# A router stage rebuilt around its dense product, with the last stage's weight quantisation moved into the second attention

**Profiler page.** How to read it: one execution, slowest core, us unless ns; L and a number is a source line. 1 busy time by engine, 2 the same in 40 slices (tenths; PEclk the granted TensorE clock), 3 DMA queues, 4 the chain that set the end, 5 groups by cost and what they waited for, 6 DMA issues and landing times. The chain is left out here.

```text
span 971.4 us, 19365 instructions
## 1 busy us (share of the span) xinstructions
PE 889.2 (92%) x6022; PEld 821.9 (85%) x6022; DVE 770.3 (79%) x1610; ACT 545.2 (56%) x1861; POOL 430.6 (44%) x339
## 2 busy tenths in 40 slices
PE   7889999999999958885789999999977899999997
PEld 5789899999999957773679999999966788888896
DVE  3678787687777837999877777787876999999996
ACT  2587788787888812224245555555553545554542
POOL 3243344343233354766443434434444555455543
PEclk9999999999999979897999999999999999999999
DMA  9400100100000041000000000000000000000001
GB/s 303 115 1 2 27 1 2 27 2 1 1 2 1 1 132 33 0 0 7 10 2 0 0 0 0 0 0 0 1 1 1 7 22 16 22 16 22 17 22 33
DMA packets 30133, 20.66 MB, mean 21 GB/s; under 512 B 15052, under 2 KB 28796, under 8 KB 30076
## 3 DMA queue, kind: packets, MB, share of 16 engines
q1 hardware_dynamic: 30076, 19.96, 7.0%
HBM read 15.37 MB, written 4.19 MB: 20 GB/s over the span
## 5 line engine op out<-in xcount | busy, mean ns | idle before, releaser
L598 ACT ACTIVATE sx<-sx,mn 128x77 f32<-128x77 f32 x512 | 176.4, 353 | 14.5 <-DVE mn L715 14.5
L409 POOL TENSOR_TENSOR sx<-sx,rs 128x1232 f32<-128x1232 f32 x32 | 72.1, 2252 | 114.7 <-DVE rs L722 114.7
L598 ACT ACTIVATION_READ_ACCUMULATOR sx<-sx,mn 128x1 f32 x512 | 99.4, 194 | 0.0
L1412 POOL TENSOR_TENSOR q_out<-q_grid,q_scale 128x960 f32<-128x960 f32 (+2 forms) x37 | 59.5, 1609 | 80.8 <-DVE q_grid L1399 80.8
L1615 ACT ACTIVATE c_sx<-c_sx,factor 128x1232 f32<-128x1232 f32 x32 | 42.4, 1326 | 75.8 <-POOL c_sx L1464 75.8
L126 PE MATMUL d_ps_g<-wgu_high,xqT_high 128*128 128x512 f32 (+1 forms) x192 | 76.1, 396 | 9.4 <-DVE xqT_low L1790 9.3
L525 PE MATMUL a_ps_y<-VO_high,pT_high 128*128 128x256 f32 x320 | 82.7, 297 | 0.4 <-ACT pT_high L588 0.4
L1464 POOL TENSOR_TENSOR c_sx<-c_sx,c_mn 128x1232 f32<-128x1232 f32 x32 | 72.1, 2252 | 19.9 <-DVE c_mn L1689 19.9
L1365 POOL TENSOR_TENSOR q_v<-q_in,q_inv 128x960 f32<-128x960 f32 (+2 forms) x37 | 59.5, 1607 | 44.4 <-DVE q_inv L1358 44.4
L525 PE MATMUL a_ps_y<-VO_low,pT_high 128*128 128x256 f32 x320 | 78.3, 283 | 0.0
L1544 PE MATMUL c_ps_o<-VB,c_pT 128*128 (+4 forms) x640 | 74.3, 272 | 0.9 <-DVE c_onT_low L1671 0.9
(11 more groups left out here) (228 smaller groups left out, 2752.4 us busy)
## 6 DMA issues: line engine op xcount, KB each, us to landing
X<-in_x SPq DMA_DIRECT2D x4, 1024.0 KB, 9.1
out<-X SPq DMA_DIRECT2D x32, 128.0 KB, 1.7
wnat<-in_ffn_gu SPq DMA_DIRECT2D x1, 1408.0 KB, 8.2
mask<-in_mask_a SPq DMA_DIRECT2D x4, 308.0 KB, 5.3
mask<-in_mask_c SPq DMA_DIRECT2D x4, 308.0 KB, 6.1
X<-in_L_WkT SPq DMA_DIRECT2D x2, 512.0 KB, 5.0
X<-in_L_WvT SPq DMA_DIRECT2D x2, 512.0 KB, 9.4
Wq<-in_L_Wq SPq DMA_DIRECT2D x1, 1024.0 KB, 9.0
```

What stands on the lines that cost most here:

```text
L409: nc.gpsimd.tensor_tensor(by_head(sx[:, t % 2, :]), by_head(sx[:, t % 2, :]), rs[:].unsqueeze(2).to_broadcast([P, H, NK]), ALU.mult).then_ ...
L598: op = nc.scalar.activation(s, s, ACT.Exp, bias=mn[:, k:k + 1], scale=-1.0, accum_out=sm[:, k:k + 1])
L1412: nc.gpsimd.tensor_tensor(blocks(span(i, qout[u][:, HALF:])), blocks(span(i, grid[:])), spread(span(i, scale[u][:])), ALU.mult).then_inc(q ...
```

**Old kernel.**

| what | value |
|---|---|
| time, median of 3 runs | 976.5 us (971.01 to 977.05) |
| the profiled execution's own time | 973.41 us |
| its span | 971.4 us |
| busy, PE | 889.2 us, 92% |
| busy, DVE | 770.3 us, 79% |
| busy, ACT | 545.2 us, 56% |
| busy, POOL | 430.6 us, 44% |

**Reference program.**

```python
def _L0_ffn_ref(x, base_W, base_b, shared_A, shared_B, routed_A, routed_B, router_W, router_b):   # E, R, K = 6, 16, 2
    base_out = einsum('bsi,oi->bso', x, base_W) + base_b
    shared_out = einsum('bsr,or->bso', einsum('bsi,ri->bsr', x, shared_A), shared_B)
    gate = softmax(einsum('bsi,ei->bse', x, router_W) + router_b)
    topk_w, topk_i = top_k(gate, K)
    sparse_w = sum(one_hot(topk_i, E) * topk_w[..., None], axis=-2)
    sparse_w = sparse_w / (sum(sparse_w, axis=-1, keepdims=True) + 1e-06)
    h = einsum('bsi,eri->bser', x, routed_A)
    routed_out = einsum('bseo,bse->bso', einsum('bser,eor->bseo', h, routed_B), sparse_w)
    return base_out + shared_out + routed_out

def _L1_ffn_ref(x, w_gate, w_up, w_down):          # fp4_linear quantises x and w in blocks of 16 to the FP4 grid
    return fp4_linear(silu(fp4_linear(x, w_gate)) * fp4_linear(x, w_up), w_down)

x = x + _L0_xattn_ref(_layernorm(x), ctx, ...)     # 16 heads, 77 keys
x = x + _L0_ffn_ref(_layernorm(x), ...)
x = x + _L1_xattn_ref(_layernorm(x), ctx, ctx, ...)
x = x + _L1_ffn_ref(_layernorm(x), w_gate, w_up, w_down)
```

**Modification.** The weight loads of the router stage start in the first attention, into a tile that is kept (`work`). In the stage, ScalarE normalises; the base bias is a 113th row of the rank-up weights, against a row of ones; the 16 pairs are unrolled; features are multiplied ahead of the dense product and have a semaphore of their own; the routing is done in three parts of 6, 5 and 5 pairs, the first two between the dense additions; all rank-up products come behind the last dense product (`UP_AT = PAIR`, so `EARLY_UPS` is 0), a pair each, over three banks. The quantisation, turning and splitting of the last stage's weights move into the second attention, in 17 units, one for each two tiles. In the last stage, the SiLU waits for the gate's columns only. The weights come as one array of another order. The core of the diff:

```diff
+                    sp.wait_ge(m_done, B * NM)
+                    sp.dma_start(WB, d["ffn0_in"].rearrange("(c p) n -> p c n", p=P)).then_inc(ld_b, 16)
+                    sp.dma_start(rB, d["ffn0_rb"].partition_broadcast(P)).then_inc(ld_b, 16)
+                    sp.dma_start(up, d["ffn0_up"]).then_inc(ld_b, 16)
...
+            def up_bank(k):
+                if k < EARLY_UPS:
+                    return ps_w[1][:]
+                n = (k - EARLY_UPS) % 3
+                return ps_w[1][:] if n == 2 else ps_d[:, n * BANK:(n + 1) * BANK]
+            def hidden_bank(k):
+                return (ps_w[0] if k <= EARLY_UPS else ps_x[k % 2])[0:LR + 1, 0:2 * P]
...
                             pe.wait_ge(x_done, j - 1)
                             pe.wait_ge(hl_out, j - 1)
-                        for o, w, n0 in ((ps_d[:, u * BANK:(u + 1) * BANK], D, 0), (ps_l[u][:, 0:2 * (LR + EXP)], LR + EXP, D)):
+                        for o, w, n0 in ((ps_l[u][:, 0:2 * (LR + EXP)], LR + EXP, D), (ps_d[:, u * BANK:(u + 1) * BANK], D, 0)):
                             for n in range(2):
                                 for c in range(DC):
                                     mm = nc.tensor.matmul(o[:, n * w:(n + 1) * w], xnT2[u][:, n, c, :], WB[:, c, n0:n0 + w],
                                                           start=(c == 0), stop=(c == DC - 1))
-                        mm.then_inc(b_done, 1)
...
+                    def hidden(k):
+                        if k == 0:
+                            pe.wait_ge(vn_out, 2)
+                        elif k <= EARLY_UPS:
+                            pe.wait_ge(hT_out, k)
+                        else:
+                            pe.wait_ge(hT_out, k - 1)
+                        pe.wait_ge(scaled, part_of(k) + 1)
+                        for n in range(2):
+                            mm = nc.tensor.transpose(hidden_bank(k)[:, n * P:(n + 1) * P], hl[:, 2 * k + n, 0:LR + 1], ident[:])
                         mm.then_inc(hT_done, 1)
-                    pe.wait_ge(wq_done, PAIR // 2)
-                    hidden(0)
-                    for g in range(T // G):
-                        if g + 1 < T // G:
-                            hidden(g + 1)
-                        if g >= 2:
-                            pe.wait_ge(z_done, 2 * (g - 1))
-                        pe.wait_ge(hT_out, g + 1)
-                        for n in range(G):
-                            o = ps_u[g % 2][n // 2][:, n % 2 * D:(n % 2 + 1) * D]
-                            mm = nc.tensor.matmul(o, hT[g % 2][:, n, :], up[:], start=True, stop=True)
+                    def up_product(k):
+                        pe.wait_ge(hT_out, k + 1)
+                        if 1 <= k < EARLY_UPS:
+                            pe.wait_ge(z_done, k)
+                        elif k in (EARLY_UPS, EARLY_UPS + 1):
+                            pe.wait_ge(x_done, PAIR)
+                        elif k > 2:
+                            pe.wait_ge(z_done, k - 2)
+                        for n in range(2):
+                            mm = nc.tensor.matmul(up_bank(k)[:, n * D:(n + 1) * D], hT[k % 2][:, n, :], up, start=True, stop=True)
                         mm.then_inc(y_done, 1)
-                        if NGU + g < len(moves):
-                            move(NGU + g)
+                    transpose_pair(0, 0)
+                    transpose_pair(1, 1)
+                    pe.wait_ge(ld_b, LD_B)
+                    for j in range(PAIR):
+                        if j + 2 < PAIR:
+                            transpose_pair(j + 2, j % 2)
+                        product_pair(j, j % 2)
+                        if j == 1:
+                            keys()
+                        if j == 3:
+                            out_row()
+                        if j in (4, 5):
+                            value_rows(j - 4)
+                        if j >= UP_AT - 1:
+                            hidden(j - UP_AT + 1)
+                        if j >= UP_AT:
+                            up_product(j - UP_AT)
+                    for k in range(EARLY_UPS, PAIR):
+                        late = k + 1 == PARTS[-1][0]
+                        if k + 1 < PAIR and not late:
+                            hidden(k + 1)
+                        up_product(k)
+                        if late:
+                            hidden(k + 1)
...
                     def front(j, u):
+                        if j == 0:
+                            act.wait_ge(shift_b, 1)
+                        if 2 * j == MOST.stop:
+                            act.wait_ge(shift_b, 2)
+                        if j >= 2:
+                            act.wait_ge(xT_done, j - 1)
+                        for n in range(2):
+                            t = 2 * j + n
+                            op = nc.scalar.activation(xn2[u][:, n, :], X[:, t, :], ACT.Identity, bias=shift[:, t:t + 1],
+                                                      scale=rstd[:, t:t + 1])
+                        op.then_inc(xn_ready, 1)
...
-                    def scaled_piece(i):
-                        if later(i):
-                            dve.wait_ge(wq_done, i)
...
-                    def rounded_piece(i):
-                        dve.wait_ge(big_done, i + 1)
-                        nc.vector.scalar_tensor_tensor(out=piece(i), in0=big[:], scalar=1.5 * ROUND, in1=piece(i),
-                                                       op0=ALU.max, op1=ALU.add).then_inc(sum_done, 1)
-                        dve.wait_ge(sum_done, i + 1)
-                        nc.vector.scalar_tensor_tensor(out=big[:], in0=big[:], scalar=1.5 * ROUND, in1=piece(i),
-                                                       op0=ALU.max, op1=ALU.subtract, reverse1=True).then_inc(grid_done, 1)
...
+                    def ranks(k):
+                        dve.wait_ge(y_done, k + 1)
+                        x = X[:, 2 * k:2 * k + 2, :]
+                        nc.vector.tensor_tensor(x, x, up_bank(k).rearrange("p (n w) -> p n w", n=2), ALU.add).then_inc(z_done, 1)
...
+                    for j in range(PAIR):
+                        if j > UP_AT:
+                            ranks(j - UP_AT - 1)
+                        dense(j, j % 2)
...
+                        for n in range(len(PARTS) - 1):
+                            if j == ROUTE_AT[n]:
+                                shifted_logits(n)
+                            if j == ROUTE_AT[n] + 1:
+                                first_expert(n)
+                            if j == ROUTE_AT[n] + 2:
+                                second_expert(n)
+                        if j > UP_AT:
+                            statistics(j - UP_AT - 1)
+                    n = len(PARTS) - 1
+                    shifted_logits(n)
+                    ranks(0)
+                    first_expert(n)
+                    ranks(1)
+                    ranks(2)
+                    second_expert(n)
+                    for k in range(PAIR):
+                        if k >= 3:
+                            ranks(k)
+                        if 2 * k < MOST.stop:
+                            statistics(k)
+                        if 2 * k == FIRST_C.stop:
+                            dve.wait_ge(stats_b, k)
                             fold_stats(dve, folds["c"], 0, FIRST_C)
...
+                        def divide_weights(k):
+                            pool.wait_ge(w_below_done, k + 1)
+                            nc.gpsimd.tensor_tensor(blocks(piece(k)), blocks(piece(k)), spread(w_inv(k)), ALU.mult).then_inc(w_v_done, 1)
+                        def rescale_weights(k):
+                            pool.wait_ge(w_grid_done, k + 1)
+                            if later(k):
+                                pool.wait_ge(turned_done, k)
+                            nc.gpsimd.tensor_tensor(blocks(w_q(0, piece_len(k))), blocks(w_big(k)), spread(w_scale(k)),
+                                                    ALU.mult).then_inc(wq_done, 1)
+                        def low_weights(k):
+                            rows = HALF if is_tile(k, UNITS) else P
+                            pool.wait_ge(whole_out, k + 1)
+                            nc.gpsimd.tensor_tensor(unit(wff[1], k)[0:rows, :], w_whole[0:rows, :], unit(wff[0], k)[0:rows, :],
+                                                    ALU.subtract).then_inc(low_done, 1)
...
+                        def turn_weights(k):
+                            rows, n = (HALF, HALF) if is_tile(k, UNITS) else (P, P)
+                            ps = ps_p[0] if is_tile(k, UNITS) else ps_w
+                            pe.wait_ge(wq_done, UNITS if is_tile(k, UNITS) else k + 1)
+                            if is_tile(k, UNITS):
+                                pe.wait_ge(pT_out, 3 * T)
+                            else:
+                                pe.wait_ge(x_done, 2 * k + 1)
+                            for c in range(DC):
```

(118 more changed lines are left out.)

473 lines of the change are left out of this document (224 added, 249 removed).

**Effect.** New time over old: 0.9724, so faster.

The change makes the kernel faster: 949.0 us median, 945.8 us the lowest, against 975.7 us; the ratio of the runs is 0.9724, 95% interval 0.9663 to 0.9785. One of the four runs behind the median took 1486 us in a slow state; the ratio leaves it out, and the median of the other three is 946.0 us. The profiled execution has a span of 943.8 us against 971.4.

A forecast was written before the change was run, and what follows sets the result against it. VectorE, not TensorE, was taken to bound the router stage. From 976.5 us: minus 33 there, plus 4 transposes and plus 6 waits in the second attention, minus 1 for SiLU, about 952 us; range 932 to 969.

The forecast's parts named there:

- the two main parts: Router stage minus 33 us; second attention plus 4 us of transposes and plus 6 us of waits.
- What bounded the router stage: Router stage, 126.8 us: VectorE sets its length, with normalisation, adds and weight quantisation; TensorE is busy only 56 us.
- The new length of the stage: Router stage: 4 us to start, 62 of TensorE, about 28 of VectorE tail; 94 us in place of 127.
- The term of TensorE: Router stage: 62 us of TensorE, 56 from the profile rows and 6 estimated for transposes and small products.
- The tail: Router stage's VectorE end, about 28 us: rank adds 10, statistics 8, third routing part with some scaling about 10.
- What comes back in the second attention: Second attention: added transposes cost TensorE about 4 us, waits from a fuller VectorE 6 us.
- The second term: Second attention: VectorE above 90% busy makes TensorE wait sometimes, 0.2 us a tile, 6 us.
- A gain from the earlier SiLU: Last stage: the earlier SiLU may save 1 to 2 us; entered in the sum as minus 1.
- The way it could have gone wrong: Second attention: evacuations and shared half-bank delay the out product 1.5 us in 32 tiles, about 991 us; slower: chance 0.05.

**Why the prediction was right.**

The prediction was 952 us; the kernel takes 949.0. The direction and the two main parts are as forecast, and their sizes miss in ways that partly cancel: the router stage lost 37.0 us in place of 33, 7.3 us came back in the second attention in place of 10, and 3.4 us of other losses were not in the forecast. Point by point:

**What bounded the router stage: right, and the main cause.** The forecast said that VectorE, not TensorE, set the length of the router stage, because it quantised the last stage's weights between the pairs. VectorE was busy for 110.3 of 127.9 us there. With that work alone left out of the kernel before, the stage took 104.9 us and the kernel 953.0 against 975.5 us beside it: the weights' work accounts for 23.0 of the 37.0 us that the stage lost. All of it lies in the loop over the pairs, which fell from 75.8 to 51.5 us and then ran at TensorE's rate, a pair every 3.05 us without a gap.

What remains is 14.0 us: 4.4 less before the first product and 15.1 less behind the last dense addition, against 5.5 more in the loop, where the kernel after has 4.3 us of products for the next layer's values and output row that came behind the loop before. Undone one at a time in the kernel after, the pieces are worth 9.4 us for routing in parts between the dense additions (stage 100.3 us in place of 90.9), 6.0 us for the normalisation on ScalarE (96.9) and 5.7 us for the early load of the router's weights (96.5, with a wait of 6.0 us for the load). These overlap and don't add up. The rank-up products stood behind the dense ones in both kernels; with six of them put among the dense products the stage took 96.2 us, 5.4 more. Putting the bias into the rank-up weights and unrolling the pairs were not measured by themselves.

The Trainium skill, Perfetto Trace Analysis, section "Optimization Strategy", says that a kernel whose most-contended engine changes over time may gain from interleaving those regimes. The traces agree: the weights' work went from a stage where VectorE was 86% busy to one where TensorE set the pace and VectorE had 47 of 223 us free, and 23.0 us went for 7.3 that came back (the 7.3 include the weights' transposes, the 23.0 don't).

**The new length of the stage: right in kind, a little long.** The forecast was 94 us from VectorE's first operation to its last rank add: 4 to start, 62 of TensorE, 28 of VectorE. It is 89.7 us (350.8 to 440.5): 4.7 until the first feature product at 355.5, 57.0 until the last dense addition at 412.5, and 28.0 behind it. The term of TensorE was mis-sized by 5 us, by two errors of opposite sign. I took 56 us of product time from rows of a stage with a granted clock of 0.85; the same products are busy for 48.3 us at 0.96. The 6 us that I put for transposes, small products and the like are 8.7. A pair takes 3.06 us at the full clock. The tail came out at its 28 us as 16 rank adds (10.8 us busy), statistics of 24 tiles (8.8) and 8.4 for the rest, against 10, 8 and 10.

**What comes back in the second attention: right in kind, 7.3 us in place of 10.** The forecast was 4 us of TensorE for the added transposes and 6 us of waits caused by VectorE's fuller schedule. With the quantisation left out there and the transposes kept, the 31 periods took 226.8 us, against 223.3 before and 230.6 after: 3.5 us for the transposes and their evacuations, 3.8 us for the quantisation on all engines. The second term was mis-sized, and the share of VectorE's time beside it rests on a misread period: I took 6.4 us for a tile, and it is 7.20 before and 7.44 after. VectorE got 0.7 us a tile more, not 1, and went from 79% to 86% of its time, not above 90%. In the middle of the stage TensorE shows 0.3 us of gaps in 23 periods, and the quantisation costs 0.07 us a period, not 0.2; half of its 3.8 us lies in the first and the last few periods.

**A gain from the earlier SiLU: not seen, about 1 us.** The last stage took 237.0 us against 236.3, so the 1 to 2 us do not show. TensorE is busy for 219.9 of 237.0 us there, as before (219.7 of 236.3). The step was not undone by itself, and the same code of the last stage took 235.8 to 237.1 us in six traces, so a gain under 1 us can't be excluded.

**What the forecast left out: 3.4 us.** The start of the second attention took 1.0 us more and the change to the last stage 2.4 us more. For the second, the kernel before with its weights' quantisation left out is nearly as slow there (25.3 us, against 25.9 after) with that stretch unchanged, and the granted clock was 0.73, against 0.85 before and 0.74 after. At nearly the same clock the two differ by 0.5 us, so most of the 2.4 goes with the clock and little with the last weight unit, which now stands there; in four more traces of the kernel after's code the stretch took 26.7 to 28.2 us at 0.57 to 0.68. The two were not separated by a run. The first attention's end at 350.0 us in place of 352.1 is no effect that I can put down to the change: in the six experiments it ended between 348.6 and 352.0.

**The way it could have gone wrong.** That the transposes' evacuation into the shared half bank would cost 1.5 us in each tile didn't happen: the whole period grew by 0.24 us.

**What to carry to other kernels.**

Read the limit of each stage by itself: work that belongs to no stage, such as preparing a later stage's weights, goes where the engine that it loads has slack, and the price there is what TensorE loses, 7.3 us here, not the engine time moved. Then look behind the loop: a serial chain of small operations costs its full length there (9.4 us) and nothing between the steps of a loop that another engine sets. Early products that depend on that chain pull its waits into the loop, so moving work forward pays only where its inputs are long ready. And size matmul terms at the clock that the new stage will have, not at the one of the rows.

**What the runs showed of the hardware.**

VectorE's normalisation (a tensor_scalar with input and output in SBUF) took 0.72 us a pair of tiles while GpSimd was idle and 1.69 to 2.68 us beside GpSimd's tensor_tensor operations. An addition of PSUM into X stayed at 0.67 to 0.69 us in both cases, and the same normalisation on ScalarE at 1.07 to 1.09 us, here beside GpSimd's work and then with GpSimd idle:

```profile
371.72 1.08 ACT L1050 ACTIVATE xn<-X,shift,rstd 128x256 f32<-128x256 f32 x2
...
381.50 1.08 ACT L1050 ACTIVATE xn<-X,shift,rstd 128x256 f32<-128x256 f32 x2
```

GpSimd in the same trace:

```profile
370.94 1.22 POOL L894 TENSOR_TENSOR KB_low<-c_kT,own_k 128x616 fp32r<-128x616 f32 x1
372.11 1.23 POOL L894 TENSOR_TENSOR KB_high<-c_kT_high,own_k 128x616 fp32r<-128x616 f32 x1
...
379.33 1.22 POOL L894 TENSOR_TENSOR KB_high<-c_kT_high,own_k 128x616 fp32r<-128x616 f32 x1 [2.26 <-PE b_ps_d L955]
380.51 0.73 POOL L927 TENSOR_TENSOR crow<-crow,c_bo 128x256 f32<-128x256 f32 x1
384.12 1.22 POOL L894 TENSOR_TENSOR KB_low<-c_kT,own_k 128x616 fp32r<-128x616 f32 x1 [2.87 <-PE b_ps_d L955]
```

The Trainium skill, SBUF — State Buffer, section "Who interferes with whom", says that tensor_scalar can enter the modes of VectorE that take the port pair shared with GpSimd, whereupon one of the two blocks for the other's whole instruction, and that ScalarE never waits on anyone. The traces agree that the one lengthens beside GpSimd and the other doesn't, with the numbers above; that the block lasts for the other's whole instruction is not shown by itself. So GpSimd's work, 74.3 us of busy time in the stage before against 33.4 after, lengthened operations on which VectorE's pace rested. How much of the stage that was is not measured; with the quantisation alone left out the loop kept TensorE's rate in spite of it.

The granted clock of a short stretch differs between executions in which that stretch has the same code. In the change to the last stage it was 0.85 in the kernel before and 0.73 in the same with the quantisation left out of the router stage; with the kernel after's code it was between 0.57 and 0.74 in five kernels. There TensorE has gaps of 1 to 2 us before the first products of the last stage. In the kernel after, all 12 of its first products over 512 columns ran at the lower level, 1.2 GHz (granted clock 0.50), from 700.0 us on, the first with 0.80 us and the others with 0.63:

```profile
704.02 0.63 PE L126 MATMUL d_ps_g<-wff_high,xqT_high 128*128 128x512 f32 x1
```

In the kernel before, the seventh of the same products, 2.7 us after the first, took 0.47 us, and the eighth 0.39, at the higher level, 2.4 GHz (granted clock 1.00 from 731.9 us on):

```profile
731.94 0.39 PE L127 MATMUL d_ps_g<-wgu_low,xqT_high 128*128 128x512 f32 x1
```

So a few us between two kernels' times can be the clock's and not the edit's.
